# Score banks in turn for the early cross-attention batches, and one GpSimd subtraction one slot later

**Profile.** How to read it: one execution, slowest core, us unless ns; L and a number is a source line. 1 busy time by engine, 2 the same in 40 slices (tenths; PEclk the granted TensorE clock), 3 DMA queues, 4 the chain that set the end, 5 groups by cost and what they waited for, 6 DMA issues and landing times.

```text
span 828.6 us, 19895 instructions
## 1 busy us (share of the span) xinstructions
PE 776.3 (94%) x7200; PEld 636.1 (77%) x7200; DVE 576.1 (70%) x1244; ACT 517.7 (62%) x1224; POOL 462.3 (56%) x582
## 2 busy tenths in 40 slices
PE   6998999999999999789798999999999999999996
PEld 4786777888777766556467888888888888999774
DVE  4535777877787998867878666776677555665754
ACT  5432466555665566565677888788777877756432
POOL 2413477767776676554346666566565677555420
PEclk9999999999999999896689999999999999999968
DMA  9787787986787664363332122222210200112222
GB/s 279 178 274 221 150 135 127 159 134 124 124 126 138 99 97 116 67 137 64 73 83 57 39 53 52 53 49 51 54 41 9 67 9 9 30 57 80 63 80 84
DMA packets 105306, 79.60 MB, mean 96 GB/s; under 512 B 43261, under 2 KB 101967, under 8 KB 104947
## 3 DMA queue, kind: packets, MB, share of 16 engines
q1 hardware_dynamic: 101850, 74.17, 42.6%
q10 hardware_dynamic: 3360, 4.18, 1.5%
HBM read 27.03 MB, written 12.96 MB: 48 GB/s over the span
## 4 chain that ended last, share of the span: by engine, by line
PE 70%; DVE 13%; ACT 4%; issue 4%; DMA 1%; POOL 0%; ACTq 0%; DVEq 0%
PE a_misc L89 13%; PE a_pair L89 12%; PE a_s L1045 10%; PE a_s L810 4%; PE a_pair L834 4%; PE a_pair L1006 4%; PE a_pair L852 3%; PE a_s L808 3%; PE a_pair L991 3%; PE a_pair L1143 3%; PE a_s L89 2%; PE a_s L968 2%; DVE a_nm L1485 2%; DVE c_z L1595 2%; PE a_pair L855 1%
## 5 line engine op out<-in xcount | busy, mean ns | idle before, releaser
L1210 ACT ACTIVATE a_pT<-a_pair 128x512 f32<-128x512 f32 x192 | 113.7, 597 | 80.2 <-PE a_pair L834 72.8
L1991 POOL TENSOR_TENSOR c_hidden<-c_hid,c_hidden 128x256 fp32r<-128x256 f32 x128 | 95.3, 745 | 122.4 <-ACT c_hidden L1374 122.3
L1485 DVE TENSOR_REDUCE a_nm<-a_s 128x2 f32<-128x512 f32 (+1 forms) x192 | 126.9, 677 | 44.8 <-PE a_s L810 44.2
L1340 ACT ACTIVATE a_pT<-a_pair 77x512 f32<-77x512 f32 x128 | 75.4, 589 | 70.5 <-PE a_pair L991 69.9
L1045 PE MATMUL a_s<-c_w,c_hidden 128*128 128x256 f32 x768 | 117.2, 292 | 0.0
L1898 POOL TENSOR_SCALAR_AFFINE_SELECT a_pT<-a_pT 128x256 f32<-128x256 f32 (+1 forms) x192 | 90.9, 493 | 21.6 <-ACT a_pT L1210 21.1
L89 PE MATMUL a_pair<-c_fxh,c_w 128*128 128x256 f32 x512 | 100.0, 288 | 1.0 <-ACT c_hid L1366 1.0
L1045 PEld LDWEIGHTS a_s<-c_w,c_hidden 128*128 128x128 f32 x768 | 98.6, 190 | 0.5 <-issue 0.4
L1660 DVE TENSOR_REDUCE a_nm<-a_s 128x5 f32<-128x385 f32 (+1 forms) x96 | 55.4, 577 | 53.0 <-PE a_s L968 52.9
L89 PEld LDWEIGHTS a_pair<-c_fxh,c_w 128*128 128x128 f32 x512 | 79.3, 191 | 1.2 <-ACT c_hid L1366 1.2
L834 PE MATMUL a_pair<-a_sq,a_sk 98*128 98x256 bf16 (+1 forms) x512 | 75.3, 250 | 3.5 <-ACT a_pT L1210 2.8
(11 more groups left out here) (266 smaller groups left out, 2111.5 us busy)
## 6 DMA issues: line engine op xcount, KB each, us to landing
a_sq<-a_parts SPq DMA_DIRECT2D x96, 128.0 KB, 4.3
a_sk<-a_parts SPq DMA_DIRECT2D x96, 128.0 KB, 4.4
a_sq<-c_parts SPq DMA_DIRECT2D x96, 128.0 KB
x<-in_xT SPq DMA_DIRECT2D x16, 256.0 KB, 5.1
res<-in_x SPq DMA_DIRECT2D x16, 256.0 KB, 5.2
out<-g_fin SPq DMA_DIRECT2D x16, 256.0 KB, 2.1
a_sk<-kc_parts SPq DMA_DIRECT2D x96, 38.5 KB
fold_rows<-x_fold ACTq DMA_DIRECT2D x1, 2496.0 KB, 10.1
```

The source lines that it names most:

```text
L1210: nc.scalar.activation(pT[g % NPT][:], stps[g % 2][:], ACT.Exp).then_inc(s_exp, 1)
L1340: nc.scalar.activation(pT[g % NPX][0:SC], st_ps[0:SC, :], ACT.Exp).then_inc(c_exp, 1)
L1485: nc.vector.tensor_reduce(nm[c % 2][:, QT * heads[0] + qt:QT * heads[-1] + qt + 1:QT], sps[g % 2][:].rearrange("p (h k) -> p h k", h=len(h ...
L1991: nc.gpsimd.tensor_tensor(hl(m), hid[n % NHID][:], f32(hh(m)), ALU.subtract).then_inc(c_hl, 1)
```

**Timings so far.**

- time, median of 3: 829.08 us (823.81 to 830.12)
- the profiled execution: 831.03 us, span 828.6 us
- PE (TensorE matmul) busy: 776.3 us, 94%
- DVE (VectorE) busy: 576.1 us, 70%
- ACT (ScalarE) busy: 517.7 us, 62%
- POOL (GpSimd) busy: 462.3 us, 56%
- cross score matmuls (L968): 512, first at 331.7 us, last at 637.2 us
- cross turned-score matmuls (L991): 256, first at 360.2 us, last at 668.9 us
- mean granted TensorE clock: 0.964 of full speed

**Computes.**

```python
h  = layernorm(x + multihead(x, x, x, sa_w..., causal=True), ln1)      # 16 heads of 16 features
h  = layernorm(h + multihead(h, ctx, ctx, ca_w..., causal=False), ln2) # the cross stage
ff = relu(h @ ff_w1.T + ff_b1) @ ff_w2.T + ff_b2                       # 256 -> 1024 -> 256
x  = layernorm(h + ff, ln3)
# then one gated attention of x on the same context:
w = softmax((x @ Wq + bq) @ (ctx @ Wk + bk).T / 16)
a = w @ (ctx @ Wv + bv)
x = x + mask * a * sigmoid(concat(x @ Wq + bq, a) @ Wg + bg)

# multihead:
att = softmax(einsum('bqhd,bkhd->bhqk', q, k) / sqrt(256))
out = einsum('bhqk,bkhd->bqhd', att, v) @ wo.T
```

**Patch.** For the cross units 0 to 35 (batches 0 to 5) scores go to the two `sps` banks in turn, and for the turned units 0 to 31 (batches 0 to 3) to the two `stps` banks in turn. The matmuls of such a unit wait for the reader of the unit before the last one, instead of the last one. Later units use the first banks, as before. The first upward product waits for the 32nd cross exponential and the first downward product for the 36th maximum. Besides, `cross_part_three`, the subtraction that makes the queries' third part, moves on GpSimd from slot 4 to slot 5, behind `cross_scale`.

```diff
     s_ps, st_ps, av_ps, hy, qm, down = sps[0], stps[0], avps[0], bank0, bank1, sps[1]
     up = [stps[1], avps[1]]
+    SOLO_S, SOLO_T = VS * 6, V * 4
+    score_bank = lambda n: sps[n % 2] if n < SOLO_S else s_ps
+    turned_bank = lambda g: stps[g % 2] if g < SOLO_T else st_ps
...
-                if n == 0:
-                    pe.wait_ge(s_max, NU - 1)
-                atleast(pe, c_max, n)
+                if n < 2:
+                    pe.wait_ge(s_max, NU - 1 + n)
+                atleast(pe, c_max, n - 1 if n < SOLO_S else n)
                 for i, h in enumerate(heads):
-                    last = mt(s_ps[:, i * SC:(i + 1) * SC], sq[c % NSTK][0:KS, h, qt * P:(qt + 1) * P],
+                    last = mt(score_bank(n)[:, i * SC:(i + 1) * SC], sq[c % NSTK][0:KS, h, qt * P:(qt + 1) * P],
...
-                if g == 0:
-                    pe.wait_ge(s_exp, NU - 1)
+                if g < 2:
+                    pe.wait_ge(s_exp, NU - 1 + g)
...
-                atleast(pe, c_exp, g)
+                atleast(pe, c_exp, g - 1 if g < SOLO_T else g)
...
-                    last = mt(st_ps[0:SC, i * S:(i + 1) * S], skx[c % NSTK][:, h, :], sq[c % NSTK][:, h, :],
+                    last = mt(turned_bank(g)[0:SC, i * S:(i + 1) * S], skx[c % NSTK][:, h, :], sq[c % NSTK][:, h, :],
...
                 if n == 0:
                     pe.wait_ge(c_wl, 2 * KT)
-                    pe.wait_ge(s_exp, NU)
+                    pe.wait_ge(c_exp, SOLO_T)
...
                 if c == 0 and m == 0:
                     pe.wait_ge(c_wl, len(pieces))
+                    pe.wait_ge(c_max, SOLO_S)
...
-                nc.scalar.activation(pT[g % NPX][0:SC], st_ps[0:SC, :], ACT.Exp).then_inc(c_exp, 1)
+                nc.scalar.activation(pT[g % NPX][0:SC], turned_bank(g)[0:SC, :], ACT.Exp).then_inc(c_exp, 1)
...
-                                        s_ps[:, 0:len(heads) * SC].rearrange("p (h k) -> p h k", k=SC),
+                                        score_bank(VS * c + u)[:, 0:len(heads) * SC].rearrange("p (h k) -> p h k", k=SC),
...
                 if s == 4:
                     shifted_rows2(n - 4)
-                    cross_part_three(n + 2)
                 if s == 5:
                     cross_scale(n - 2, 1)
+                    cross_part_three(n + 2)
```

**Effect.** The edit hardly moved the run time (-0.49%).

The changed kernel took 824.89 us, the median of 20 runs (822.58 to 828.13), beside 829.11 us (823.81 to 832.23, 20 runs) before: ratio 0.9951, 95% interval 0.9938 to 0.9963. That is 4.2 us less by the medians. The profiled execution took 824.87 us, with a span of 822.5 us against 828.6 us, and its mean granted clock was 0.973 against 0.964.

A forecast was written before the change was run, and what follows sets the result against it. The prediction took TensorE as the limit from 455 us on, with its waits before that to be saved. It summed 829.1 - 5.5 (waits) - 2 (clock) = 821.6, say 822 us, range 812 to 829 us.

The forecast's parts named there:

- within 1% as was called likeliest: Whole kernel: a time within 1% of before had chance 0.57, faster by over 1% 0.38, slower by over 1% 0.05.
- 5.5 us of waits: From 330 to 436 us: second banks save 5 to 6 us of TensorE's waits, entered in the sum as 5.5 us.
- 2 us of clock: Before 455 us: fewer gaps may keep TensorE's clock up for longer until other engines limit; counted as 2 us.
- the line that carried the gain: GpSimd's third-part subtraction one slot later: a batch's lead before its scores, no TensorE transfer wait seen; counted as nothing.
- the 1.76 us in the chain of waits: VectorE's long slot: 1.76 us of centring delays the maximum and next scores; a second bank removes the wait of about 2 us.
- the 10.0 us of TensorE's waits for the single banks: From 330 to 436 us: TensorE idle 7.6 us for VectorE's maxima and 2.4 us for ScalarE's exponentials.
- a part that may come back: Part of the 10.0 us returns as other waits, since turning the maxima still needs the batch's last maximum.
- From 455 us on: From 455 us TensorE is busy all the time at full clock, so earlier savings reach the end whole.
- The other side: Queries' transfers come late for the scores: 1 us exposed in some 12 batches, ending at 834 us; slower by over 1%: 0.05.

**Why the prediction was right in its time and wrong in its reasons.**

The time came out at 824.9 us, inside the forecast 812 to 829 us, 3 us above the forecast 822 us, and within 1% as was called likeliest. The reasons behind it did not hold, so that it came this near is luck: the two terms of the sum, 5.5 us of waits and 2 us of clock, stood for the banks, which alone gained nothing that shows, and the line that carried the gain was counted as nothing.

**The cause of the gain.** The forecast counted nothing for the GpSimd subtraction one slot later. It is the main cause. With that line moved and nothing else, the kernel took 824.5 us against 828.4 us (ratio 0.9969, 0.9942 to 0.9996). With the whole change but this line it took 827.7 us against 829.2 us (0.9987, 0.9971 to 1.0003). And with the whole change and the subtraction done a second time in its old slot, all of the gain was gone: 830.1 us against 829.6 us (1.0007), part of it because the second subtraction also took GpSimd's time. In its old slot the subtraction ran beside VectorE's centring of a later batch, both read two tensors from SBUF, and the pair of centrings took 1.76 us instead of 0.86 us. A memset there, which only writes, left it at 0.86 us and the kernel at 823.4 us against 829.6 us (0.9928). That the meeting is the cause, and not something else that comes with the later slot, is argued from these durations; the queries' transfers, which start later too, were not tried apart.

The Trainium skill, "SBUF — State Buffer", section "Who interferes with whom", says that a VectorE instruction with two SBUF inputs contends with a GpSimd instruction that reads SBUF and not with one that only writes it. The traces agree on both halves: 1.77 us beside the subtraction, 0.86 us beside the memset.

I read the 1.76 us in the chain of waits as the length of that work. It was the hint: two instructions on 128x256 elements, which take 0.87 us together in the same kernel from 468 us on. Whoever asks what GpSimd did at 392.34 us finds the subtraction at 392.52 us.

**The waits.** The forecast took 5 to 6 of the 10.0 us of TensorE's waits for the single banks as saved. The waits named are indeed gone, and others took their place: between the first cross score and the first upward product TensorE idled for 16.25 us before and 16.33 us after. The second bank lets TensorE run one unit of scores ahead; then it stands before the products with the values, for VectorE's transpose, which comes behind the same long slot, 1.44 us in the slots of batch 3 and 2.44 us in those of batch 4. What I named as a part that may come back, the turning of the maxima, was not the main one, and all came back and not half.

**The clock.** The forecast counted 2 us for it. Between the same two marks TensorE's busy time fell by 6.6 us for the same 744 matmuls, at a mean granted clock of 0.85 instead of 0.79. But 2.5 us of it (13.68 - 11.23) lie in slots that end before the first centring that got shorter, so this pair of traces does not show what the moved subtraction did. The kernel with the subtraction alone moved does, as its profiled execution had nearly the clock of the one before (0.965 and 0.964): TensorE's wait behind the centring fell from 2.04 us to 1.14 us, and the span from 828.6 us to 827.9 us. So in these two executions the shorter centrings by themselves are worth below 1 us, of 3.9 us between the two medians, and the rest came with a higher clock: 0.974 to 0.982 in eight of twelve runs, where 31 of 35 runs of the kernel before were at 0.973 or below. That gaps do cost clock was shown apart: with eight matmuls put into the gap at 393 us of the kernel before, the slots behind it ran at a clock of 0.96 instead of 0.70. Why the moved subtraction raises the clock in most runs and not in all was not followed; the clock differs from one execution of the same kernel to the next, 0.964 to 0.976 in those 35 runs, with times of 824 to 832 us.

**From 455 us on.** The forecast took TensorE as busy at full clock from there to the end, from a row that ends at 475 us. In the kernel before it was busy for 96.3 us of the 100 us from 600 us on, and its clock was 0.94 from 700 to 822 us. It did no harm here: of 6.5 us saved before that in the traces, 6.1 us reached the end.

**The other side.** The late transfers of the queries, which were to be the way to 834 us, did not come up: no wait of TensorE for a transfer is among those between 330 and 640 us, before or after.

**What stays open.** Whether the banks add anything to the moved subtraction. Alone they are not told from nothing; with it the ratio is 0.9941 to 0.9951 where the subtraction alone has 0.9969, and the intervals overlap.

**What to carry to other kernels.**

When an instruction on VectorE takes twice as long as its twins elsewhere in the trace, look at what GpSimd reads in that moment before you plan around the wait it causes: moving the GpSimd work by one slot gained something (ratio 0.9969) and the second banks without it nothing that shows (0.9987). A second buffer pays only if what comes next in the engine's order does not wait for the same late engine; compare the sum of idle time over equal work, not the one line of waits that vanished. And judge parts of a half-per-cent change by medians, since a single profiled execution of the banks alone looked as fast as the whole change.

**What I had not expected of the hardware.**

The granted clock stayed at the 1.2 GHz level for very different times after similar gaps, although TensorE was then busy nearly without a break. Before, a gap of 1.14 us ended at 373.94 us, and the stretch at the low level lasted until about 387 us; after, a gap of 1.43 us ended at 373.91 us, and the clock was back by about 379 us. The windows that follow the gap, of before and then of after, show the matmuls that got through:

```profile
375.00:385.00 10.00, 9.64 (x65) 6.05 (x58) 6.73 (x16) 4.75 (x10) 2.04 (x2) 0.50 0.52 103
```

```profile
375.00:385.00 10.00, 9.28 (x85) 6.53 (x84) 8.68 (x20) 5.53 (x12) 3.69 (x4) 0.83 0.50 100
```

Nothing in the two traces tells why the one lasted so much longer. The moved subtraction is not the reason: with it alone, the clock from 375 to 385 us was 0.50 as well. With the score banks in turn and the subtraction in its old slot it was 0.83, as after the whole change, though these kernels' medians show no gain. What of this is the kernel's and what the single execution's, one trace of each cannot tell.

The collision is also not all gone. In the slots of cross batch 4 the other GpSimd addition, that of the second normalization's shift, still meets the centring after the change (timelines of GpSimd and VectorE), and the pair takes 1.93 us:

```profile
403.18 1.27 POOL L1950 TENSOR_TENSOR res<-c_z,ln_b 128x512 f32<-128x512 f32 x1 [1.02 <-ACT c_z L1249]
```

```profile
403.20 1.93 DVE L1599 SCALAR_TENSOR_TENSOR c_z<-res,mv,ln_g 128x256 f32<-128x256 f32 x2
```
